# A token shift moved from a VectorE subtraction into four matmuls that accumulate on the logits, with the step of a software pipeline put in another order

### What does this kernel compute?

```python
xn = rms_norm(x, gamma_x)
se = rms_norm(slot_embeds, gamma_slot)
logits = jnp.einsum('bsd,etd->bset', xn, se)
dispatch = jax.nn.softmax(logits, axis=1)                      # over the tokens
slots = jnp.einsum('bsd,bset->betd', xn, dispatch)
h = jax.nn.gelu(slots @ w1, approximate=False)
processed = h @ w2
combine = jax.nn.softmax(logits.reshape(b, s, e * t), axis=-1) # over the slots
out = jnp.einsum('bnd,bsn->bsd', processed.reshape(b, e * t, d), combine)
```

### What was edited?

The four subtractions of the shift leave VectorE together with the tile `shifted`. Instead the shift is added to the logits where they lie in PSUM: one matmul against ones for each of the four chunks, accumulating (`start=False`), where there was one matmul into a bank of its own. ScalarE takes the exponential straight from PSUM, and the next step's logits now wait for that exponential and not for the negation. The pieces of the step also stand in another order on TensorE, VectorE and GpSimd.

```diff
--- before.py
+++ after.py
@@ -1455,7 +1455,6 @@
         token_shift = bufs("token_shift", [NT, NT, P], BF16)
         slot_exps = bufs("slot_exps", [P, SC, T])
         slot_sums = bufs("slot_sums", [P, SC])
-        shifted = bufs("shifted", [P, SC, T])
         dispatch = bufs("dispatch", [P, NT, SLOTS])
         combine = bufs("combine", [P, SC, T])
         slot_inv = bufs("slot_inv", [P, SC])
@@ -1474,12 +1473,12 @@
         names = """idx_ready y_gathered var_a rstd_a var_b rstd_b var_e rstd_e qk_squared kept mix_added xb_ready
             xb_bias_ready xb_turned xb_cols_ready qk_ready qk_sq_ready qk_rms_ready q_rows_ready
             k_rows_ready v_rows_ready kv_heads_ready xc_ready xn_ready xn_cols_ready by_slot_ready slot_exps_ready
-            shares_ready token_peak_ready dispatch_ready token_shift_ready shift_spread combine_ready
+            shares_ready token_peak_ready dispatch_ready token_shift_ready by_slot_shifted combine_ready
             slots_ready slots_cols_ready hid_ready gelu_ready proc_ready
             processed_ready mix_ready final_ready final_stored""".split()
         S = {n: pair(n, l1) for n in names}
         counted_over_both = """q_turned q_cols_ready kv_sum_ready att_ready att_rows_ready att_turned att_cols_ready wout_ready
-            xn_turned minus_logits_ready chunk_peak_ready chunk_peak_turned shares_turned token_peak_turned shifted_ready""".split()
+            xn_turned minus_logits_ready chunk_peak_ready chunk_peak_turned shares_turned token_peak_turned""".split()
         for n in counted_over_both:
             S[n] = [sem(n, l1)] * U

@@ -1526,8 +1525,6 @@
         peak_turned = banks[:, 7, 0:T // 2].bitcast(BF16)
         token_turned = banks[:, 7, T // 2:T // 2 + P // 2].bitcast(BF16)

-        shift_rows = banks[:, 7, T:2 * T]
-
         with nc.Block() as block:

             @block.sync
@@ -1577,10 +1574,10 @@
                     def slot_logits(half):
                         pe.wait_ge(S["xn_cols_ready"][uf], nf + 1)
                         if b:
-                            pe.wait_ge(S["minus_logits_ready"][ub], (nb * 2 + ub) * SC + SC)
+                            pe.wait_ge(S["combine_ready"][ub], nb + 1)
                         for s in (2 * half, 2 * half + 1):
                             last = pe.matmul(by_slot(s), slot_cols[:, s * P:(s + 1) * P], xn_cols[uf][:, :],
-                                             start=(s % 2 == 0), stop=(s % 2 == 1), skip_group_check=True)
+                                             start=(s % 2 == 0), stop=False, skip_group_check=True)
                         last.then_inc(S["by_slot_ready"][uf], 1)

                     def hidden(c):
@@ -1657,10 +1654,13 @@
                         pe.transpose(token_turned[0:NT, :], token_peak[uf][:, :], ident_bf[:, :]
                                      ).then_inc(S["token_peak_turned"][uf], 1)

-                    def spread_shift():
+                    def shift_logits():
                         pe.wait_ge(S["token_shift_ready"][uf], nf + 1)
-                        pe.matmul(shift_rows, ones_bf[0:NT, :], token_shift[uf][:, :, :].rearrange("c j p -> c (j p)"),
-                                  start=True, stop=True).then_inc(S["shift_spread"][uf], 1)
+                        shift = token_shift[uf][:, :, :].rearrange("c j p -> c (j p)")
+                        for s in range(SC):
+                            last = pe.matmul(by_slot(s), ones_bf[0:NT, :], shift,
+                                             start=False, stop=True, skip_group_check=True)
+                        last.then_inc(S["by_slot_shifted"][uf], 1)

                     def turn_shares(half):
                         pe.wait_ge(S["shares_ready"][uf], nf * 2 + half + 1)
@@ -1678,7 +1678,7 @@
                         pe.wait_ge(S["processed_ready"][ub], nb + 1)
                         pe.wait_ge(S["combine_ready"][ub], nb + 1)
                         if f:
-                            pe.wait_ge(S["shifted_ready"][uf], nf * 2 + uf + 1)
+                            pe.wait_ge(S["token_shift_ready"][uf], nf + 1)
                         for j in range(NT):
                             for s in range(SC):
                                 last = pe.matmul(banks[:, 7, j * N129:(j + 1) * N129],
@@ -1715,31 +1715,32 @@
                     if a:
                         keep_busy(0 if f else 1)
                         attention()
+                    if b:
+                        process(1)
                     if f:
                         turn_chunk_peak()
                     if b:
-                        process(1)
                         process(2)
                     if f:
                         turn_token_peak()
+                    if b:
+                        process(3)
                     if a:
                         keep_busy(0 if f else 1)
                         turn_attention()
-                    if b:
-                        process(3)
                     if f:
-                        spread_shift()
+                        turn_shares(0)
+                        shift_logits()
                     if a:
                         keep_busy(1)
                         attention_out()
                     if f:
-                        turn_shares(0)
                         turn_shares(1)
+                    if b:
+                        mix()
                     if e:
                         keep_busy(8 if not a else 2 if not f else 0)
                         turn_xb()
-                    if b:
-                        mix()
                     if f:
                         make_slots()

@@ -1807,8 +1808,8 @@
                                        ).then_inc(S["dispatch_ready"][uf], 1)

                     def combine_exponentials():
-                        act.wait_ge(S["shifted_ready"][uf], nf * 2 + uf + 1)
-                        act.activation(combine[uf][:, :, :], shifted[uf][:, :, :], ACT.Exp, scale=-1.0
+                        act.wait_ge(S["by_slot_shifted"][uf], nf + 1)
+                        act.activation(combine[uf][:, :, :].rearrange("p (b c) t -> p b (c t)", b=2), LT, ACT.Exp
                                        ).then_inc(S["combine_ready"][uf], 1)

                     def slot_columns():
@@ -1918,16 +1919,16 @@
                                            ).then_inc(S["rstd_a"][ua], 1)

                     if a:
+                        add_bias()
                         root_mean_squares()
-                        add_bias()
+                    if "C" in parts:
+                        normal_b()
+                    if f:
+                        keep_rows()
                     if e:
                         normal_e()
-                    if f:
-                        keep_rows()
                     if "G" in parts:
                         gather(*at(3))
-                    if "C" in parts:
-                        normal_b()
                     if a:
                         normal_a()
                         ca.close()
@@ -2089,12 +2090,6 @@
                                           token_turned[0:NT, :].unsqueeze(1).to_broadcast([NT, NT, P]),
                                           ALU.mult).then_inc(S["token_shift_ready"][uf], 1)

-                    def shift_chunks():
-                        dve.wait_ge(S["shift_spread"][uf], nf + 1)
-                        dve.tensor_tensor(shifted[uf][:, :, :], minus_logits[uf][:, :, :],
-                                          shift_rows.unsqueeze(1).to_broadcast([P, SC, T]), ALU.subtract
-                                          ).then_inc(S["shifted_ready"][uf], 1)
-
                     def sum_a():
                         dve.wait_ge(S["wout_ready"][ua], na * 2 + ua + 1)
                         dve.wait_ge(S["xb_bias_ready"][ua], na + 1)
@@ -2149,34 +2144,32 @@
                         taken_e = stats_e()
                     if f:
                         negate(0)
-                        negate(1)
+                    if e:
+                        spread_e(taken_e)
                     if a:
                         scale_keys()
                     if f:
-                        negate(2)
+                        negate(1)
                     if a:
                         positive_keys()
                         query_rows()
                     if f:
+                        negate(2)
                         negate(3)
-                    if e:
-                        spread_e(taken_e)
+                    if a:
+                        heads_apart()
+                        head_sums()
                     if f:
                         pair_chunks()
-                    if a:
-                        head_sums()
-                        heads_apart()
+                    if e:
+                        normalise_e()
                     if f:
                         chunk_peaks()
-                    if e:
-                        normalise_e()
```

(8 more changed lines are left out.)

### What did one profiled run look like?

The page is one execution under the profiler, slowest core; times in us unless marked ns, Lnnn a source line. Parts: engine busy times, 40 slices in busy tenths (PEclk is TensorE's granted clock), DMA queues, the critical chain, the costliest instruction groups (busy, mean ns, idle before and its releaser), DMA issues. The chain is left out here.

```text
span 662.5 us, 14390 instructions
## 1 busy us (share of the span) xinstructions
PE 587.6 (89%) x3655; PEld 470.6 (71%) x3656; DVE 464.1 (70%) x1599; ACT 401.2 (61%) x947; POOL 281.8 (43%) x544
## 2 busy tenths in 40 slices
PE   4389988899782799999979799999999999999985
PEld 3377877777671699999934477777777777777763
DVE  3889999998935255555526588888888888888741
ACT  2488878977652244444401467766776667766762
POOL 1325566766665211111034345545544445543310
PEclk9699999999985699999999799999999999999999
DMA  5081121121112687777400000000000000000000
GB/s 155 17 265 55 45 77 55 48 63 56 49 45 88 217 234 237 236 237 233 136 25 8 8 9 18 9 16 16 16 12 12 16 16 16 16 17 10 9 8 17
DMA packets 39170, 46.72 MB, mean 71 GB/s; under 512 B 5152, under 2 KB 30816, under 8 KB 39136
## 3 DMA queue, kind: packets, MB, share of 16 engines
q1 hardware_dynamic: 35232, 39.24, 19.2%
q0 software_dynamic: 3328, 6.82, 3.5%
q10 hardware_dynamic: 576, 0.26, 0.1%
HBM read 34.58 MB, written 7.80 MB: 64 GB/s over the span
## 5 line engine op out<-in xcount | busy, mean ns | idle before, releaser
L490 ACT ACTIVATE gate<-banks,b_cols 128x128 f32<-128x128 f32 x156 | 44.5, 368 | 58.4 <-PE banks L463 58.4
L463 PE MATMUL banks<-xg_cols,w 128*128 128x128 f32 x624 | 78.4, 280 | 0.3 <-ACT xg_cols L497 0.3
L463 PEld LDWEIGHTS banks<-xg_cols,w 128*128 128x128 f32 x624 | 75.1, 197 | 0.6 <-issue 0.6
L522 DVE SCALAR_TENSOR_TENSOR hidden<-banks,b_cols,gate 128x128 f32<-128x128 f32 x156 | 44.0, 344 | 44.9 <-ACT gate L490 35.4
L1641 PE MATMUL banks<-ffn_w,act_cols 128*128 128x128 f32 x512 | 67.2, 280 | 1.4 <-ACT act_cols L1762 1.4
L1641 PEld LDWEIGHTS banks<-ffn_w,act_cols 128*128 128x128 f32 x512 | 60.7, 192 | 4.8 <-ACT act_cols L1762 3.0
L1593 PE MATMUL banks<-slots_cols,ffn_w 128*128 128x512 f32 x128 | 60.4, 595 | 1.1 <-ACT slots_cols L1816 1.1
L548 POOL DMA_DIRECT2D xg<-sorted_x x40 | 21.9, 546 | 80.9 <-PE banks L472 59.6
L1762 ACT ACTIVATE act_cols<-banks 128x512 f32<-128x512 f32 x64 | 38.2, 599 | 19.3 <-PE banks L1593 19.1
L453 PE MATMUL banks<-w,hidden 128*128 x312 | 41.3, 275 | 0.5 <-DVE hidden L522 0.5
L718 PE MATMUL banks<-key_in,cm_wk 128*128 128x256 f32 x128 | 37.0, 416 | 3.7 <-DVE key_in L1138 3.6
(11 more groups left out here) (247 smaller groups left out, 1537.3 us busy)
## 6 DMA issues: line engine op xcount, KB each, us to landing
w<-w_dram SPq DMA_DIRECT2D x39, 512.0 KB, 4.6
xg<-sorted_x POOLq DMA_DIRECT2D x40, 64.0 KB, 4.0
sorted_y<-y_rows SPq DMA_DIRECT2D x39, 64.0 KB, 3.6
x_in_rows<-x_dram SPq DMA_DIRECT2D x16, 128.0 KB, 2.1
x_res<-x_dram SPq DMA_DIRECT2D x16, 128.0 KB, 2.1
xa<-normed SPq DMA_DIRECT2D x16, 128.0 KB, 2.0
out_dram<-final SPq DMA_DIRECT2D x16, 128.0 KB, 1.8
stage<-normed SPq DMA_DIRECT2D x14, 128.0 KB, 2.1
```

The costliest lines, as they stand in the source:

```text
L463: last = pe.matmul(bank(u, k, c * P, (c + 1) * P), w1[parity][u][:, lo:lo + P], xg_cols[u][:, :], start=True, stop=True)
L490: act.activation(gate[u][:, c, :], bank(u, 2, c * P, (c + 1) * P), ACT.Sigmoid, bias=b1_cols[:, bass.ds(e1 * GC + XC + c, 1)]).then_inc(ga ...
L522: last = dve.scalar_tensor_tensor(hidden[u][:, c, :], bank(u, 1, c * P, (c + 1) * P), b1_cols[:, bass.ds(e1 * GC + c, 1)], gate[u][:, c, : ...
```

### What were the times without the change?

| what | value |
|---|---|
| median of three runs | 664.13 us (664.02 to 666.09) |
| the profiled execution: its own time | 664.13 us |
| its span | 662.5 us |
| TensorE busy, whole span | 587.6 us (89%) |
| VectorE busy | 464.1 us (70%) |
| ScalarE busy | 401.2 us (61%) |
| GpSimd busy | 281.8 us (43%) |
| one full step of the layer-2 pipeline, from the chain of waits (L1692 begins at 554.97, 572.79 and 590.61 us) | 17.82 us |

### What did the forecast say?

TensorE, always busy in a full step, sets the time: 0.32 - 0.12 = 0.20 us a step, 16 times, is 3.2 us, less about 1 us at the ends, so about +2.2 us, 666.3 us, range 661.5 to 670.

### Faster or slower?

New time over old: 1.0074, so slower.

| | before | after |
|---|---|---|
| median of six runs | 664.19 us (664.02 to 667.6) | 669.94 us (669.05 to 671.06) |
| ratio to before | | 1.0074, 95% interval 1.0051 to 1.0096 |
| span of the profiled execution | 662.5 us | 669.6 us |
| TensorE busy | 587.6 us | 595.7 us |
| VectorE busy | 464.1 us | 444.1 us |

The change made the kernel slower. VectorE lost 20 us of work and TensorE gained 8 us. The profiled execution itself took 671.23 us, 1.3 us above the median, so its span is not compared with that of before as a whole. The second layer takes more of the span than the "last 200 us" named further up: its first memsets begin at 334 us before and at 336 us after, so it is about the last 330 us.

What follows compares the result with a forecast made beforehand.

Steps and rivals of the forecast that it cites:

- The cost of the added matmuls: On TensorE, three added matmuls of 256 bf16 columns cost about 0.11 us each, 0.32 us a step.
- The removed subtraction: VectorE's 1.22 us subtraction lies beside the path; its removal gives back about 1 us in the steps at both ends.
- The new order gives back 0.12 us a step: Reordered TensorE pieces save 0.06 us at the turned attention and another 0.06 at the mix, each step.
- a gain for the attention's transposes: Turned attention, 0.37 us against 0.22 for other pairs, gains 0.06 us with the last expert matmuls put between.
- the same excess behind the shift matmul: The piece after the shift matmul takes some 0.2 us more than its four matmuls stream; that cost stays.
- The second gain: At the mix on TensorE, the new order gives back another 0.06 us a step.
- Query rows that VectorE finishes earlier give nothing: Earlier query rows save nothing: the first expert matmuls load right after the last gelu, which doesn't move.
- The token peaks, which come later on VectorE, may cost 0.1 us: Behind stage E's normalising, token peaks arrive about when TensorE asks for them, which may cost 0.1 us.
- The sum: 0.20 us a step, 16 times, is 3.2 us; less about 1 us at the ends, about +2.2 us.
- The rival: New order removes 0.5 us of chain waits, step 0.2 us shorter, about 661 us; faster by over 0.3%: chance 0.25.

### Why the direction was right and the size too small

**The cause.** In a full step of this pipeline TensorE is the only limit: over four steps it was busy 71.28 of 71.28 us before and 72.75 of 72.75 after, at a granted clock of 1.00 (2.4 GHz). The change turns one matmul of 256 bf16 columns into four. That took the piece from 0.21 to 0.54 us, and the step from 17.82 to 18.19. Issuing the old shift matmul four times in the otherwise untouched kernel gave a step of 18.15 us and 669.65 us against 665.11, a ratio of 1.0071 where the whole change has 1.0074. Nothing that VectorE no longer does comes back in such a step: with four matmuls in the old order the step was 18.15 us with the subtraction and 18.15 us without it.

**The cost of the added matmuls: right.** The prediction took 0.11 us for each from two bf16 transposes of 128 columns and so 0.32 us a step; the runs have 0.33. The same columns in two matmuls took 0.53 us where four took 0.54, so the price is per column. By the Trainium skill, "TensorE: Matmul & The Clock Gate", section "Back-to-back issue gap", the isolated gap is columns / 2.4 + 2.5 ns, an estimate of 0.109 us for 256 columns; the trace agrees with 0.33 us for three. That page's section "Why this matters for your kernels" says that a single matmul over 32 rows takes the same time as one over 128. The trace agrees in kind: the shift matmuls contract over only 2 rows, and 256 columns cost them 0.11 us, as much as the two transposes of 128 columns over 128 rows.

**The removed subtraction: right, with less back at the ends.** The prediction called it off the path, with about 1 us back in the steps at both ends. In the last two steps, where TensorE waits for others, its removal was worth 0.75 us with four matmuls and the old order in both kernels (34.23 against 34.98 us). In the first steps, up to the first `make_slots`, it was worth nothing (42.76 us without it, 42.54 with it).

**The new order gives back 0.12 us a step: wrong, and this is the step that failed.** It took 0.04 us: the step is 18.19 us in the new order and 18.15 in the old one, both with the four matmuls. The prediction counted a gain for the attention's transposes, which took 0.37 us where others take 0.22, with the last expert matmuls put between. They did fall to 0.22. But the expert matmuls that now stand behind the small bf16 pieces lengthened by 0.20 us, from 1.84 + 0.89 to 0.89 + 0.95 + 1.09. The excess belonged to whatever f32 work follows a bf16 piece, and the new order only handed it on to a piece that pays more: with the bf16 transpose of the token peaks put back ahead of the attention's transposes, the expert matmuls took 1.84 us again and the transposes 0.37. The prediction had seen the same excess behind the shift matmul, 0.64 us for the attention output, and left it in place there, where it indeed stayed; it did not ask which f32 piece would stand behind the bf16 transpose of the token peaks in the new order. The second gain, 0.06 us at the mix, didn't come: the mix takes 1.79 us in both.

**Query rows that VectorE finishes earlier give nothing: right.** Keys times values took 0.05 us less and the first expert matmuls 0.04 more. Their weight load waits for the last gelu: it began 0.06 us after the gelu's end before and 0.05 us after it in the changed kernel.

**The token peaks, which come later on VectorE, may cost 0.1 us: they cost nothing** by waiting. Their transpose takes 0.15 us in both kernels, and in the changed one VectorE had them ready 0.42 us ahead of it.

**The sum.** 0.20 us a step was forecast and 0.37 measured; 0.16 of the missing 0.17 us are those of the new order. Over the first thirteen of the fifteen steps between the first and the last `make_slots` that is 4.8 us; the last two even out, and the steps ahead of the first bring 0.5 us. Of the 5.75 us between the medians this leaves 0.4 us that no run places. 666.3 us was forecast and 669.94 measured, 0.06 us inside the range, which ended at 670: that it lies inside is luck, as the sum had 2.2 us where 5.75 came.

**The rival** was that most of the 1.1 us a step that TensorE loses in small pieces over its streaming time are waits that the new order takes away, for a time of about 661 us. The losses stayed, and they are of two kinds. Some are waits, as that of the first expert matmuls for the last gelu, and the new order left them within 0.05 us (1.04 and 1.08 us; keys times values 0.59 and 0.54). The others stand at the f32 pieces behind a small bf16 piece, and where that piece got another neighbour they went over to it.

**The new order alone** is worse: with the subtraction and the one shift matmul kept, it has a step of 18.42 us and 673.29 us against 665.11. The mix now stands so close behind the shift matmul that it waits for the subtraction of 1.22 us to read the shift from the bank that both use; that costs TensorE 0.54 us a step. The four matmuls remove that wait, but in the old order it didn't exist.

### What carries over to other kernels?

Where one engine is busy all the time, count only what a change adds to or takes from that engine: moving 1.22 us of work off an engine with idle time onto 0.33 us of the full one is a loss of 0.33 us. When a piece takes longer than its like, look at what stands ahead of it before calling the difference a wait; if the excess goes with the neighbour, reordering only moves it. And test the parts of a compound change in both backgrounds: here the order costs 0.04 us a step with the four shift matmuls and 0.60 with one matmul and the subtraction.

### What did the runs show of the hardware that wasn't expected?

An f32 piece right behind a small bf16 piece pays for it, and how much depends on both. Eight f32 matmul instructions of 128 columns (one expert piece) took 0.89 us elsewhere, 0.95 behind the two bf16 transposes of the chunk peaks and 1.09 behind the one of the token peaks; a pair of f32 transposes took 0.22 us elsewhere and 0.37 behind that one. The number of bf16 matmuls doesn't decide it: the attention output took 0.64 us behind one shift matmul, behind four of 256 columns and behind two of 512. What also differs is the shape of their weights, 128 x 128 for the chunk peaks, 128 x 2 for the token peaks and 2 x 128 for the shift; which property counts wasn't tried. In the timeline of the changed kernel, the f32 pieces behind the chunk peaks (590.70) and behind the token peaks (591.94), and one behind an f32 piece (593.04):

```profile
590.70 0.97 PEld L1638 LDWEIGHTS banks<-ffn_w,act_cols 128*128 128x128 f32 x8
590.75 1.11 PE L1638 MATMUL banks<-ffn_w,act_cols 128*128 128x128 f32 x8
591.79 0.08 PEld L1654 LDWEIGHTS banks<-ident_bf,token_peak 128*2 128x2 bf16 x1
591.94 0.97 PEld L1638 LDWEIGHTS banks<-ffn_w,act_cols 128*128 128x128 f32 x8
591.94 1.16 PE L1638 MATMUL banks<-ffn_w,act_cols 128*128 128x128 f32 x8
593.04 0.47 PEld L1672 LDWEIGHTS banks<-consts,slot_exps 128*128 128x128 f32 x4
593.15 0.60 PE L1672 MATMUL banks<-consts,slot_exps 128*128 128x128 f32 x4
```

Behind an f32 piece the weight load begins 0.11 us ahead of the first matmul, and the piece pays nothing. Behind the chunk peaks it begins 0.05 us ahead, and the piece pays 0.06 us; behind the token peaks load and matmul are recorded as beginning together, and it pays 0.20. So the less of the load is hidden, the more the piece costs. That this is the mechanism is read from these rows and was not tested by itself.

The new order also changed how long some of VectorE's instructions take, off the path. The scaling of `k_rows` grew from 288 to 458 ns (means of nine, 455 to 605 us). The normalising of stage E into `xb` took 0.76 and 0.34 us for its two halves in the step before and about 0.34 us for each in the changed kernel. What moved is an addition on GpSimd, `x_kept`. In the timeline it runs beside `xb` before and beside `k_rows` after:

```profile
565.06 0.74 POOL L1902 TENSOR_TENSOR x_kept<-xc,zeros 128x256 f32<-128x256 f32 x1
565.12 1.02 DVE L1960 TENSOR_SCALAR xb<-summed_e,mean_var_e,rstd_e 128x128 f32<-128x128 f32 x2 [0.20 <-POOL rstd_e L1880]
```

```profile
585.95 0.74 POOL L1903 TENSOR_TENSOR x_kept<-xc,zeros 128x256 f32<-128x256 f32 x1
586.37 0.46 DVE L2026 TENSOR_SCALAR k_rows<-k_rows 128x256 f32<-128x256 f32 x1
```

The Trainium skill, "SBUF — State Buffer", section "Terms", says that VectorE and GpSimd take turns at a pair of SBUF ports, each for a whole instruction, and that the loser waits. These rows agree. `k_rows` began when the addition had 0.32 us to go (to 586.69) and ended 0.14 us after it, at 586.83; the first half of `xb` began 0.06 us behind the addition and ended 0.08 us after it, at 565.88. So the loss was 0.17 us in the one case and 0.42 in the other, depending on how much of the addition was left.
